# K projection by column-half matmuls of 64 tokens in a fused attention and gated int8 layer on 8 cores

## What was changed

K of a tile is computed by 32 matmuls in place of 8. Each takes 64 tokens as its stationary operand (64 columns) and, as its moving operand, the 256 weight columns of the even (h = 0) or odd (h = 1) heads. The h = 0 matmul writes partitions 0 to 63, the h = 1 matmul partitions 64 to 127 of the same bank; m chooses the 64 tokens and the half of the bank. So each result lands on the partitions where `kT` needs it: the ScalarE copy to `ktmp`, the swap matmul and the load of its matrix are gone, and VectorE scatters with one copy of 128 partitions in place of two of 64. Besides, waits that other waits imply are left out: ScalarE's wait for the value matmuls ahead of each exponential (`s_av`), its wait for the x tile ahead of each normalisation, TensorE's wait for the exponential ahead of the value matmuls where an earlier wait covers it, and one of two waits ahead of the gate's matmuls.

```diff
@@ vector_program, scatter
-                v4 = sT[i % 2][:].rearrange("p (sl he) -> p sl he", sl=2) \
-                                 .rearrange("p sl (h e) -> p sl h e", h=8)
-                lo = v4[0:64, :, 0::2, :].transpose([0, 2, 3, 1])
-                hi = v4[64:128, :, 1::2, :].transpose([0, 2, 3, 1])[:, :, :, ::-1]
-                v.wait_ge(s_sw, i + 1)
-                v.wait_ge(s_kt, i + 1)
-                v.tensor_copy(kd[0:64, :, :, 2 * i:2 * i + 2], lo)
-                v.tensor_copy(kd[64:128, :, :, 2 * i:2 * i + 2], hi).then_inc(s_sca, 1)
+                v.wait_ge(s_k, i + 1)
+                v.tensor_copy(kd[:, :, :, 2 * i:2 * i + 2], sT[i % 2][:, 0:512].rearrange(
+                    "p (m q d) -> p q d m", m=2, q=NPAIR)).then_inc(s_sca, 1)
@@ scalar_program
             if e[0] == "norm":
                 i = e[1]
-                a.wait_ge(s_nmr, i + 1)
-                a.wait_ge(s_x[i % 4], 16 * (i // 4 + 1))
                 if i >= 2:
                     a.wait_ge(s_tr, i - 1)
+                a.wait_ge(s_nmr, i + 1)
...
-            elif e[0] == "kv":
-                i = e[1]
-                a.wait_ge(s_k, i + 1)
-                if i >= 2:
-                    a.wait_ge(s_sw, i - 1)
-                a.activation(ktmp[i % 2][:], sT[i % 2][:, 0:512], AF.Copy).then_inc(s_kt, 1)
...
                 a.wait_ge(s_sc, u + 1)
-                if u >= NE:
-                    a.wait_ge(s_av, u - NE + 1)
                 a.activation(eT[u % NE][:]...
@@ tensor_program
+    Wkv = Wk[:].rearrange("p k (q h d) -> p k q h d", q=NPAIR, h=2)
...
-                for k in range(8):
-                    ins = t.matmul(sA, xnT[:, c, k, 128 * j:128 * j + 128], Wk[:, k, :],
-                                   start=(k == 0), stop=(k == 7))
+                for m in (0, 1):
+                    for k in range(8):
+                        for h in (0, 1):
+                            ins = t.matmul(
+                                sT[i % 2][64 * h:64 * h + 64, 256 * m:256 * m + 256],
+                                xnT[:, c, k, 128 * j + 64 * m:128 * j + 64 * m + 64],
+                                Wkv[:, k, :, h, :], start=(k == 0), stop=(k == 7))
                 ins.then_inc(s_k, 1)
...
-                t.wait_ge(s_kt, i + 1)
-                t.matmul(sB, psw[:], ktmp[i % 2][:], start=True, stop=True).then_inc(s_sw, 1)
...
                     if n == 0:
                         t.wait_ge(s_w8, 16)
-                    bank_free(b)
-                    t.wait_ge(s_free, plan.bank("xt", i) + 1)
+                    t.wait_ge(s_free, max(b - 1, plan.bank("xt", i) + 1))
...
-                if u >= 2:
+                if u >= 2 and u - 1 > exps:
                     t.wait_ge(s_exp, u - 1)
+                    exps = u - 1
...
                 if u in masked:
                     t.wait_ge(s_msk, masked[u] + 1)
-                else:
+                elif u + 1 > exps:
                     t.wait_ge(s_exp, u + 1)
+                    exps = u + 1
```

More of the change, by code:

```diff
@@ L232, in build_program @@
     idb_h = nc.dram_tensor("idb", [128, 128], BF16, kind="ExternalInput").ap()
-    psw_h = nc.dram_tensor("psw", [128, 128], BF16, kind="ExternalInput").ap()
     out_h = nc.dram_tensor("out", [S, DL], F32, kind="ExternalOutput").ap()
@@ L252, in build_program @@
     idb = sb("idb_s", [128, 128], BF16)
-    psw = sb("psw_s", [128, 128], BF16)
     nhalf = sb("nhalf", [128, 1], F32)
@@ L274, in build_program @@
     Wv = sb("Wv", [128, 8, DL], BF16, first)
+    Wkv = Wk[:].rearrange("p k (q h d) -> p k q h d", q=NPAIR, h=2)
     xst = [sb(f"xst{i}", [128, D], F32, first) for i in range(4)]
     xnb = [sb(f"xnb{i}", [128, D], BF16, first) for i in range(2)]
-    ktmp = [sb(f"ktmp{i}", [128, DL], BF16, first) for i in range(2)]
     first.close()
@@ L307, in build_program @@
     s_xn, s_tr, s_xT = sem("act_xn"), sem("pe_tr"), sem("dve_xnT")
-    s_k, s_kt, s_v, s_sw, s_vev = sem("pe_k"), sem("act_ktmp"), sem("pe_v"), sem("pe_swap"), sem("act_v")
+    s_k, s_v, s_vev = sem("pe_k"), sem("pe_v"), sem("act_v")
     s_sca = sem("dve_scatter")
@@ L347, in sync_program @@
                 if n == 0:
-                    s.wait_ge(s_sw, NT)
                     s.wait_ge(s_sca, NT)
@@ L501, in scalar_program @@
         a.dma_start(out=idb[:], in_=idb_h).then_inc(s_id, 16)
-        a.dma_start(out=psw[:], in_=psw_h).then_inc(s_id, 16)
         a.dma_start(out=wscB[:], in_=wsc_h.partition_broadcast(128)).then_inc(s_cst, 16)
@@ L545, in bank_free @@
                 t.wait_ge(s_xT, NT - 1 + b)
+        exps = 0
         for e in plan.seq:
@@ L551, in tensor_program @@
                 if i == 0:
-                    t.wait_ge(s_id, 32)
+                    t.wait_ge(s_id, 16)
                 if i >= 2:
@@ L562, in tensor_program @@
                 c, j = i // 4, i % 4
-                sA, sB = sT[i % 2][:, 0:512], sT[i % 2][:, 512:1024]
                 vp = O[:, 512 * (i % 2):512 * (i % 2) + 512]
@@ L701 @@
     ident_b = np.eye(128, dtype=ml_dtypes.bfloat16)
-    pswap = np.zeros((128, 128), dtype=ml_dtypes.bfloat16)
-    pswap[(np.arange(128) + 64) % 128, np.arange(128)] = 1
     nc = _get_nc(S)
@@ L718 @@
             "bia": np.ascontiguousarray(bia[hs:hs + DL]),
-            "idb": ident_b, "psw": pswap,
+            "idb": ident_b,
         })
```

## The program it belongs to

```python
xn = layernorm(x)                                   # x: [4, 4096, 1024] f32
qkv = einsum('bsd,de->bse', xn, W)                  # 16 heads, Dh = 64
q = transpose(pre_q, (0, 2, 1, 3)).reshape(-1, S, Dh)
v = transpose(pre_v, (0, 2, 1, 3)).reshape(-1, S, Dh)
k = transpose(pre_k, (0, 2, 3, 1)).reshape(-1, S, Dh)   # [S, H, Dh] -> [H, Dh, S], then READ AS [H, S, Dh]
a = softmax(causal(q @ k.T / 8))
s = a @ v
x_q, x_scale = quantize_rows_int8(xn)
g = silu(x_q @ weight_q.T * x_scale * weight_scale + bias)
return x + s * g
```

## The kernel as it stood

| what | value |
|---|---|
| time, median of 3 runs | 739.8 us (739.6 to 740.6) |
| the profiled execution | 739.2 us, span 737.6 us on the slowest core |
| TensorE busy | 656.2 us (89%), 6944 matmuls |
| ScalarE busy | 595.3 us (81%) |
| VectorE busy | 352.5 us (48%) |
| GpSimd busy | 211.6 us (29%) |
| chain that ended last, by engine | TensorE 46%, ScalarE 34%, issue 10%, DMA 4% |
| stretch 80 to 100 us: TensorE, VectorE, ScalarE busy | 19.61, 15.28, 10.04 us of 20 |
| stretch 260 to 360 us: TensorE, VectorE, ScalarE busy | 93.21, 40.37, 97.29 us of 100 |

### Its profile

One profiled execution on the slowest core, in us unless ns is written; L12 is line 12 of the kernel. 1 busy time (PEld: TensorE's weight loads), 2 busy tenths in 40 slices (PEclk: granted clock), 3 DMA queues, 4 the chain that ended last, 5 costly groups with the idle time before them and its releaser, 6 DMA issues.

```text
span 737.6 us, 19945 instructions; the slowest of 8 cores (734.1 to 737.6 us)
## 1 busy us (share of the span) xinstructions
PE 656.2 (89%) x6944; PEld 322.6 (44%) x6944; DVE 352.5 (48%) x641; ACT 595.3 (81%) x705; POOL 211.6 (29%) x329
## 2 busy tenths in 40 slices
PE   1399999999999989999999999999998999999873
PEld 0144444444444445444444444444444444444442
DVE  3078887886653433434443434443333434444332
ACT  1054555445899999999999989999988999999882
POOL 2032222231231313322311222222222233334454
PEclk9999999999999999999999989999999999999995
DMA  8939433511211302103102110222222122142223
GB/s 167 173 95 236 130 117 116 178 51 44 73 30 59 86 4 86 52 9 88 59 2 87 58 29 31 88 59 60 59 60 56 47 72 59 31 116 59 59 72 101
DMA packets 47839, 56.39 MB, mean 76 GB/s; under 512 B 2432, under 2 KB 39296, under 8 KB 47744
## 3 DMA queue, kind: packets, MB, share of 16 engines
q1 hardware_dynamic: 43008, 50.34, 23.3%
q0 software_dynamic: 4160, 4.19, 3.8%
q10 hardware_dynamic: 576, 0.59, 0.4%
HBM read 49.35 MB, written 8.39 MB: 78 GB/s over the span
## 4 chain that ended last, share of the span: by engine, by line
PE 46%; ACT 34%; issue 10%; DMA 4%; DVE 2%; POOL 2%; ACTq 1%; POOLq 0%; DVEq 0%
ACT eT L535 32%; PE sT L628 11%; PE O L646 11%; PE O L579 7%; PE sT L571 7%; DMA Wv<-wv 4%; PE pm L601 3%; PE pm L613 2%; PE pm L557 2%; ACT th L528 1%; PE pm L590 1%; PE sT L583 1%; POOL z L389 1%; ACTq L534 1%; POOL eT L395 1%
## 5 line engine op out<-in xcount | busy, mean ns | idle before, releaser
L535 ACT ACTIVATE eT<-sT 128x1024 bf16<-128x1024 f32 (+1 forms) x576 | 507.0, 970 | 32.2 <-PE sT L628 24.3
L646 PE MATMUL O<-v_aug,eT 128*128 128x65 bf16 x4224 | 220.9, 196 | 13.8 <-POOL eT L395 11.9
L646 PEld LDWEIGHTS O<-v_aug,eT 128*128 128x128 bf16 x4224 | 158.7, 98 | 122.5 <-issue 117.5
L628 PE MATMUL sT<-xnT,kT 64*128 64x512 bf16 (+3 forms) x896 | 169.4, 371 | 23.0 <-ACT eT L535 18.7
L628 PEld LDWEIGHTS sT<-xnT,kT 64*128 64x128 bf16 x896 | 49.5, 93 | 123.9 <-issue 117.9
L395 POOL TENSOR_SCALAR_AFFINE_SELECT eT<-eT 128x256 bf16<-128x256 bf16 x128 | 54.0, 438 | 160.9 <-ACT eT L535 159.4
L613 PE MATMUL pm<-w8s,xqT 128*128 128x512 bf16 x256 | 92.4, 381 | 1.3 <-DVE xqT L460 1.2
L601 PE MATMUL pm<-xnT,Wq 128*128 128x512 bf16 x256 | 92.8, 389 | 0.0
L519 ACT ACTIVATE ktmp<-sT 128x512 bf16<-128x512 f32 x32 | 19.1, 597 | 83.9 <-PE sT L571 83.9
L474 DVE SCALAR_TENSOR_TENSOR z<-pm,xsc,wscB 128x512 f32<-128x512 f32 x32 | 24.0, 750 | 108.7 <-PE pm L613 108.4
L571 PE MATMUL sT<-Wk,xnT 128*128 128x512 bf16 x256 | 62.2, 387 | 13.8 <-DMA Wk<-wk 13.8
(11 more groups left out here) (43 smaller groups left out, 487.9 us busy)
## 6 DMA issues: line engine op xcount, KB each, us to landing
xst<-x SPq DMA_DIRECT2D x32, 512.0 KB, 4.1
x<-x SPq DMA_DIRECT2D x32, 512.0 KB, 4.3
xres<-xr SPq DMA_DIRECT2D x32, 256.0 KB, 4.3
out<-outs SPq DMA_DIRECT2D x32, 256.0 KB, 2.6
Wk<-wk POOLq DMA_DIRECT2D x1, 1024.0 KB, 26.9
Wv<-wv POOLq DMA_DIRECT2D x1, 1024.0 KB, 30.8
Wq<-wq POOLq DMA_DIRECT2D x1, 1024.0 KB, 15.3
w8s<-w POOLq DMA_DIRECT2D x1, 1024.0 KB, 18.5
```

What stands on the lines that cost most here:

```text
L535: a.activation(eT[u % NE][:].rearrange("p (b n) -> p b n", b=2)[:, :, o:512], sT[u % 2][:].rearrange("p (b n) -> p b n", b=2)[:, :, o:512] ...
L628: ins = t.matmul(sT[u % 2][:, 512 * h + o:512 * h + 512], kT[64 * h:64 * h + 64, P, 128 * jb:128 * jb + 128], qT[c][64 * h:64 * h + 64, P, ...
L646: ins = t.matmul(O[:, 512 * h + 65 * it:512 * h + 65 * it + 65], eT[u % NE][:, 512 * h + 128 * it:512 * h + 128 * it + 128], v_aug[:, jb, ...
```

## Expected

It took TensorE alone to bound the first part, ScalarE and TensorE in turns attention: 739.8 + 2 (K's weight loads) - 6 (ScalarE's wait) = 735.8 us. Range 727 to 752 us; faster 0.50, same 0.08, slower 0.42.

## Measured

Faster: a run takes 1.6% less time than it did.

| | before | after |
|---|---|---|
| time, median | 739.85 us (739.6 to 740.6, 4 runs) | 728.1 us (727.0 to 728.6, 4 runs) |
| ratio | | 0.9838, 95% interval 0.9821 to 0.9855 |
| TensorE busy | 656.2 us, 6944 matmuls | 651.5 us, 7680 matmuls |
| ScalarE busy | 595.3 us | 578.2 us |
| VectorE busy | 352.5 us | 327.8 us |

A forecast was written before the change was run, and what follows sets the result against it.

The forecast's parts named there:

- The two column halves run at once: First part, K: 16 pairs of 256-column matmuls, halves at once, take 16 x 0.108 = 1.73 us a tile, as before.
- Two changes of the array's mode per tile, and weight loads not quite hidden, +0.26 us a tile: First part, TensorE: entering and leaving half-array mode costs +0.2 us a tile, 32 partly hidden weight loads 0.06.
- ScalarE and VectorE have slack there, so the ktmp copy and the halved scatter that go free nothing by themselves: First part, up to about 175 us: TensorE alone bounds it, so dropping ScalarE's copy and halving VectorE's scatter gains nothing.
- the gap of 0.08: First part: TensorE's gap before the transposes, 0.08 us of the 4.36 us tile.
- +0.06 a tile and +2 us for the part: First part: mode changes eat the swap's -0.21; weight loads add 0.06 us a tile, 32 x 0.06 = +2 us.
- One wait fewer ahead of the exponentials, -6 us: Attention, ScalarE: the dropped wait cost 0.06 us where the queue had no slack; about 100 exponentials profit, -6 us.
- halves that run one after the other: First part, slower case: K costs 3.46 us a tile, +55 us, about 790 us; slower overall had chance 0.42.
- weight loads that show: First part, milder slower case: loads showing by 0.3 us a tile bring 743 us; slower overall had chance 0.42.

## Looking back

### Why the forecast had the direction right and the size wrong

The forecast was 735.8 us, 4 us faster; the kernel took 728.1 us, 12 us faster (ratio 0.9838, 0.9821 to 0.9855). The gain has two halves of equal size. Attention is 6.9 us shorter, 6.1 of it because one redundant wait of ScalarE ahead of each exponential is gone. The first part is 7.0 us shorter, because ScalarE no longer copies K ahead of a normalisation, so the transposes of the next tile are no longer held (0.24 us a tile), and because a stall of VectorE's making at the end of the part is gone (0.86 us). The forecast had the first half and missed the second.

**The two column halves run at once: right.** The forecast took it from the score matmuls, and put the time at about 790 us if it was not so. In the changed kernel 32 matmuls of 256 columns took 1.87 us; one after the other at the kernel's own 0.216 us per 512 columns they would have taken 3.46.

**Two changes of the array's mode per tile, and weight loads not quite hidden, +0.26 us a tile: right in size.** K took 1.87 us in place of 1.73 and V behind it 1.83 in place of 1.73, +0.24. With K put back to eight full matmuls in the changed kernel, without copy or swap, the tile went from 4.15 to 3.90 us and the kernel took 719.85 us. So the half-column matmuls cost 7.4 us over the first part, and the swap matmul they replace had cost 0.22 us a tile. How much of the 0.24 us is the mode and how much the weight loads, no run tells apart. The Trainium skill says under "Key Properties" of "TensorEngine Tiling (Array Packing)" that a change of tiling mode drains TensorE, and gives no figure. The trace agrees in that full matmuls behind the half-column ones are slower, 1.83 us in place of 1.73.

**"ScalarE and VectorE have slack there, so the ktmp copy and the halved scatter that go free nothing by themselves": wrong, and this is the step that failed.** For the copy (`ktmp`) it failed in every tile. ScalarE was busy only 10.04 of 20 us in this part. But its order was K's copy, then the normalisation for the tile after next, and the copy could not start before K ended. The normalisation ended at 84.76 us, and the first weight load of the transposes followed at 84.87. An engine half idle thus held the bottleneck in every tile, for 0.08 us of gap and 0.16 us of starting from rest. The forecast lists the gap of 0.08 but gives it no cause and no price, and does not ask why the transposes took 0.61 us there and 0.45 behind the first swap. The test was direct: in the kernel before, with nothing changed but the normalisation put ahead of the copy on ScalarE, the transposes went to 0.45 us with no gap and the tile from 4.36 to 4.12 us (the kernel took 737.5 us, since a new stall of 2 us came at the end of the part). That kernel keeps ScalarE's wait for the x tile, so this wait does not lengthen the tile. Per tile the account is -0.22 (swap) - 0.24 (transposes) + 0.24 (K and V) = -0.22, against a measured 4.15 - 4.36 = -0.21. Over about 29 tiles that is some 6 of the 7.0 us. The forecast had +0.06 a tile and +2 us for the part.

**For the scatter the same step failed at the end of the first part.** There VectorE takes on the first quantisation and becomes the limit for a few tiles, which left TensorE idle 0.86 us before the change; that idle is the rest of the 7.0 us. In the changed kernel with its single scatter of 128 partitions split again into two of 64, a stall of 1.1 us came back and the first part grew by 1.3 us (the whole time by less than the runs resolve). With the old copy and swap, ScalarE's order mended and the same waits left out of attention, the steady tile is as short (4.12 us) but the late stall is 2 us long, with a slower clock behind it on six of the eight cores, and the kernel took 733.7 us (0.9901, 0.9878 to 0.9924). So this reordering does not replace the change: the half-column matmuls gain nothing in the steady tile by themselves, but the copy and the second scatter they make needless cost time at the end, 3.3 us of the first part. A further 2.1 us of that kernel's attention part stay unexplained, and an order that puts the normalisation first in the steady tiles alone was not run.

**One wait fewer ahead of the exponentials, -6 us: right.** With that wait alone put back the kernel took 733.9 us (0.9916, 0.9888 to 0.9943) and attention was 560.9 us again, against 554.8 without and 561.7 before. With TensorE's waits put back instead it took 727.85 us, so they are worth nothing that these runs resolve. With all of these waits left out of the kernel with the old K and the normalisation first, attention gained 4.3 us and not 6.9, and why is open. The forecast took 0.02 + 0.04 us for a wait that the queue passes with no slack, and about 100 such exponentials. In the records the shortest time from ScalarE's first wait to its exponential fell from 117 to 62 ns. About 185 of the 576 exponentials had only that minimum ahead of them, so some 185 x 0.055 = 10 us were to be had and some 6 came through. The mechanism and the price of one wait hold. That 100 x 0.06 hit the measured 6 is in part luck, since the count was an estimate and no run counts the exponentials that profit.

**The range** was 727 to 752 us and held the time, near its lower end. The weight on slower, 0.42, rested mostly on halves that run one after the other or weight loads that show.

### What to carry to other kernels

Ask of every instruction on the bottleneck engine that is longer than its like elsewhere, or has a small gap marked "issue" ahead of it: what was its operand's producer doing? A producer that is half idle can still end last in each round, because something ahead of it in its own queue waits for the bottleneck; put what depends on nothing recent first. Then look at the stretches where the load differs: here that order took 0.24 us off every steady tile and brought a stall of 2 us at the end. Test redundant waits engine by engine: 569 of them cost 6 us on ScalarE, 480 on TensorE nothing that could be measured, though TensorE was busy for 93 and ScalarE for 97 of the 100 us from 260 to 360 us of the kernel before. Before replacing a small matmul by a change of array mode, price the way in and out; here the two were equal (0.24 against 0.22 us).

### What the runs showed of the hardware that was not expected

- A wait that is already met is not free on ScalarE: 55 ns (117 to 62 ns) between the engine's release and its start.
- A row of eight transposes took 0.45 us right behind other matmuls and 0.61 us when TensorE started from rest, so a gap of 0.08 us in the chain stood for a loss of 0.24. The swap matmul shows the same 0.16 us: 0.38 us after the idle of 2.04 us, 0.22 in the steady tiles.
- After an idle of 2.03 to 2.04 us the granted clock fell to its lower level on 9 of the 16 cores of the two kernels that had such an idle and stayed up on the other 7. Where it fell on the slowest core, it read 0.66 on average over 5 us and eight K matmuls took 3.12 us in place of 1.73. After idles of 0.86 us (eight cores) and 1.1 us (eight cores) it did not fall.
